# The bias of the first layer norm, added in ScalarE's copy of the turned tokens

### What does this kernel compute?

```python
mu = jnp.mean(x, axis=-1, keepdims=True)
var = jnp.mean((x - mu) ** 2, axis=-1, keepdims=True)
x_norm = (x - mu) / jnp.sqrt(var + LN_EPS) * ln_w + ln_b
q = _l2norm(split_heads(x_norm @ Wq))
k = _l2norm(split_heads(x_norm @ Wk))
v = split_heads(x @ Wv)              # v does not see ln_w and ln_b
...
align = jnp.einsum('bhtd,bhsd->bhts', q, k)
resonance = jax.nn.sigmoid((align - THRESH) * SHARP)
```

### What was edited?

Each block of turned tokens is copied out of PSUM twice by ScalarE: first with the norm's scale and bias applied per partition (`normT`, for q, k and the gate), then plain (`hT`, for v). The bias matmul of each quarter, `lnb_all` and `w_scaled` are gone; the semaphore counts of `setup` drop by one.

```diff
+            normT = scratch("normT", [P, TB])
-            w_scaled = scratch("w_scaled", [P, 2 * D + H])
-            lnb_all = scratch("lnb_all", [P, P])
...
                 wait(act, qkv_mm, b * SUB)
+                nc.scalar.activation(normT[:], UB, ACT.Identity, scale=col(V_LNW), bias=col(V_LNB)).then_inc(normT_ready, 1)
                 nc.scalar.activation(hT, UB, ACT.Copy).then_inc(hT_ready, 1)
...
             def project_qkv(b, turned):
-                pe.wait_ge(hT_ready, b + 1)
+                pe.wait_ge(normT_ready, b + 1)
                 if b == 0:
-                    pe.wait_ge(setup, 4)
+                    pe.wait_ge(setup, 3)
                 wait(pe, qk_copied, 4 * turned)
                 for j in range(SUB):
                     wait(pe, raw_ready, max(b * SUB + j - 1, 0))
-                    bank, h, n = (GB, OB)[j % 2], hT[:, j * P:(j + 1) * P], 2 * D + H
-                    nc.tensor.matmul(bank[:, 0:n], lnb_all[:], w_qkv[:, 0:n], start=True, stop=False)
-                    nc.tensor.matmul(bank[:, 0:n], h, w_scaled[:], start=False, stop=True)
-                    nc.tensor.matmul(bank[:, n:NQKV], h, w_qkv[:, n:NQKV], start=True, stop=True).then_inc(qkv_mm, 1)
+                    bank, r, n = (GB, OB)[j % 2], slice(j * P, (j + 1) * P), 2 * D + H
+                    nc.tensor.matmul(bank[:, 0:n], normT[:, r], w_qkv[:, 0:n], start=True, stop=True)
+                    if j == 0:
+                        pe.wait_ge(hT_ready, b + 1)
+                    nc.tensor.matmul(bank[:, n:NQKV], hT[:, r], w_qkv[:, n:NQKV], start=True, stop=True).then_inc(qkv_mm, 1)
...
             def norms(j0, j1):
-                    v.tensor_copy(lnb_all[:], col(V_LNB).to_broadcast([P, P])).then_inc(setup, 1)
...
             def set_up():
-                link(v.tensor_reduce(w_qkv[:, 2 * D:2 * D + H], gk_prod[:], AX_X, ALU.add))
-                v.tensor_scalar(w_scaled[:], w_qkv[:, 0:2 * D + H], col(V_LNW), None, ALU.mult).then_inc(setup, 1)
+                v.tensor_reduce(w_qkv[:, 2 * D:2 * D + H], gk_prod[:], AX_X, ALU.add).then_inc(setup, 1)
```

More of the change, by code:

```diff
@@ L302, in build @@
         hT_ready = sem("hT_ready")
+        normT_ready = sem("normT_ready")
         qkv_mm = sem("qkv_mm")
@@ L891, in gate_rows @@
                 if i == 0 and g == 0:
-                    pe.wait_ge(setup, 7)
+                    pe.wait_ge(setup, 6)
                 nc.tensor.matmul(GB[:], gm_a[:], qT[:, g, :], start=True, stop=False)
@@ L1197, in set_up @@
                 link(v.tensor_tensor(gk_prod[:], w_qkv[:, D:2 * D].rearrange("p (h d) -> p h d", d=HD), gk, ALU.mult))
-                link(v.tensor_reduce(w_qkv[:, 2 * D:2 * D + H], gk_prod[:], AX_X, ALU.add))
-                v.tensor_scalar(w_scaled[:], w_qkv[:, 0:2 * D + H], col(V_LNW), None, ALU.mult).then_inc(setup, 1)
+                v.tensor_reduce(w_qkv[:, 2 * D:2 * D + H], gk_prod[:], AX_X, ALU.add).then_inc(setup, 1)
             def gate_weights():
                 v.tensor_copy(gq16[:, 0:1], col(V_GQ)).then_inc(setup, 1)
-                dve.wait_ge(setup, 5)
+                dve.wait_ge(setup, 4)
                 link(v.tensor_tensor(gq_parts[:, 0:1], col(V_GQ), gq16[:, 0:1], ALU.subtract))
```

### Where does the old version spend its time?

One profiled execution on the slowest core, in us unless ns is written; L12 is line 12 of the kernel. 1 busy time (PEld: TensorE's weight loads), 2 busy tenths in 40 slices (PEclk: granted clock), 3 DMA queues, 4 the chain that ended last, 5 costly groups with the idle time before them and its releaser, 6 DMA issues.

```text
span 710.1 us, 15315 instructions
## 1 busy us (share of the span) xinstructions
PE 611.9 (86%) x5928; PEld 257.5 (36%) x5928; DVE 413.4 (58%) x1105; ACT 565.1 (80%) x663; POOL 164.6 (23%) x149
## 2 busy tenths in 40 slices
PE   3677999999999999999999999999999998148850
PEld 2553211112322344433333444423334444148740
DVE  6876284930552455437744566377355663767986
ACT  1578899999899999989989999899899996014520
POOL 1113000000013211200415312005143210053863
PEclk9999999999999999999999999999999999668985
DMA  8610001630025344430344534304444442059812
GB/s 321 233 44 31 30 9 19 237 141 1 9 63 165 120 124 124 152 94 1 108 139 140 158 117 136 107 1 124 129 134 145 125 135 85 0 165 335 321 42 56
DMA packets 47639, 82.02 MB, mean 116 GB/s; under 512 B 5456, under 2 KB 25168, under 8 KB 47568
## 3 DMA queue, kind: packets, MB, share of 16 engines
q1 hardware_dynamic: 45088, 76.31, 33.2%
q0 software_dynamic: 2048, 4.20, 2.1%
q10 hardware_dynamic: 432, 0.54, 0.3%
HBM read 64.59 MB, written 16.45 MB: 114 GB/s over the span
## 4 chain that ended last, share of the span: by engine, by line
PE 72%; DVE 12%; issue 6%; POOL 4%; ACT 4%; DMA 2%; POOLq 0%; DVEq 0%
PE AV L884 37%; PE GB L958 14%; PE S L870 7%; PE UO L870 3%; PE GB L905 2%; ACT res L754 2%; POOL work L658 2%; DVE gate_q L1551 1%; DVE coll L1268 1%; DVE work L1392 1%; PE GB L953 1%; POOL xs_dram L632 1%; POOL res L646 1%; PE UO L850 1%; PE GB L894 1%
## 5 line engine op out<-in xcount | busy, mean ns | idle before, releaser
L754 ACT ACTIVATE res<-S 128x1024 f32<-128x1024 f32 x348 | 349.1, 1066 | 23.2 <-PE S L870 11.2
L884 PE MATMUL AV<-res,vg 128*8 128x512 f32 x2048 | 304.5, 596 | 1.8 <-DVE coll L1268 1.8
L754 ACT ACTIVATE res<-UO 128x1024 f32<-128x1024 f32 x164 | 175.1, 1067 | 8.3 <-PE S L870 6.7
L658 POOL TENSOR_TENSOR work<-work 128x512 f32<-128x512 f32 x64 | 81.5, 1275 | 280.2 <-DVE work L1392 278.8
L870 PE MATMUL S<-qT,kT 32*128 32x512 f16 x696 | 103.8, 386 | 2.4 <-ACT res L754 2.0
L1385 DVE TENSOR_SCALAR work<-GB,scl 128x512 f32<-128x512 f32 x55 | 44.5, 809 | 63.3 <-PE GB L958 61.3
L958 PE MATMUL GB<-xT,gu_ring 128*128 128x128 f16 x1044 | 74.0, 221 | 6.0 <-DVE gate_q L1551 2.3
L870 PEld LDWEIGHTS S<-qT,kT 32*128 32x128 f16 x696 | 25.8, 91 | 143.9 <-ACT res L754 91.7
L729 ACT ACTIVATE work<-work,scl 128x512 f32<-128x512 f32 x64 | 46.8, 732 | 37.4 <-DVE work L1385 30.3
L632 POOL DMA_INDIRECT xs_dram<-xrow,slot x32 | 32.4, 1013 | 188.7 <-issue 145.6
L958 PEld LDWEIGHTS GB<-xT,gu_ring 128*128 128x128 f16 x1044 | 59.1, 98 | 25.8 <-issue 17.4
(11 more groups left out here) (256 smaller groups left out, 694.0 us busy)
## 6 DMA issues: line engine op xcount, KB each, us to landing
gu_ring<-gu_dram SPq DMA_DIRECT2D x48, 512.0 KB, 3.4
dn_ring<-dn_dram SPq DMA_DIRECT2D x52, 256.0 KB, 2.9
work<-in_gu SPq DMA_DIRECT2D x8, 512.0 KB, 10.7
gu_dram<-gu_ring SPq DMA_DIRECT2D x8, 512.0 KB, 2.6
kT<-gu_dram SPq DMA_DIRECT2D x8, 512.0 KB, 6.3
ys_dram<-work SPq DMA_DIRECT2D x45, 64.0 KB, 2.7
work<-in_down SPq DMA_DIRECT2D x8, 256.0 KB, 11.3
dn_dram<-dn_ring SPq DMA_DIRECT2D x8, 256.0 KB, 2.9
```

Of the source, the lines that this page charges most:

```text
L658: nc.gpsimd.tensor_tensor(hid[u % 2], prod[u % 2], sg[u % 2], ALU.mult).then_inc(hid_ready, 1)
L754: nc.scalar.activation(res[:, k % 2, 2 * half:2 * half + 2, :].rearrange("p h t -> p (h t)"), score_banks(i, k, half).rearrange("p h t -> ...
L884: mm = nc.tensor.matmul(AV[32 * j:32 * j + HD, :], vg[:, s, G * g + j, :], res[:, k % 2, j, :], start=s == 0, stop=s == ST - 1)
```

### How fast was the old version?

| what | value |
|---|---|
| time, median of 3 | 712.57 us (710.4 to 712.69) |
| span of the profiled execution | 710.1 us |
| TensorE (PE) busy | 611.9 us, 86% |
| ScalarE (ACT) busy | 565.1 us, 80% |
| VectorE (DVE) busy | 413.4 us, 58% |
| GpSimd (POOL) busy | 164.6 us, 23% |

### What was expected?

Behind the first 60 us TensorE and ScalarE are both full, so the opening's gains should last. 0.2 + 2.2 + 0.4 + 1.0 = 3.8 us, less 0.4, gives 3.4 us: 709.2 us, between 706.8 and 712.0 us.

### What happened to the run time?

Change in run time: -0.3%.

| | time, median | ratio to before, 95% interval |
|---|---|---|
| before | 711.3 us (20 runs) | |
| with the change | 709.57 us (20 runs) | 0.997 (0.9962 to 0.9978) |

So the change makes the kernel 0.3% faster, 2.1 us by the ratio (1.6 to 2.7 us). The profiled execution has a span of 707.0 us, ScalarE is busy for 567.5 us (+2.4) and TensorE for 607.5 us (-4.4).

What follows compares the result with a forecast made beforehand.

Steps and rivals of the forecast that it cites:

- Spread of the bias off VectorE's chain, 0.2 us: Opening, VectorE's chain: spreading the bias over 128 columns lies on the chain, 0.23 us, and its removal gains 0.2 us.
- Block 0, 2.2 us: Block 0's projection: four bias matmuls on the chain, 3.1 us, less 0.9 us for work running before the clock rises.
- Block 1, nothing: Block 1: removed bias matmuls give nothing, as ScalarE waits for VectorE's 5.8 us chain; it only starts earlier by block 0's gain.
- Block 2, net 1.0 us: Block 2's projection: bias matmuls behind ScalarE's first copy count, the second quarter being late as well; net about 1.0 us.
- Block 3, net 0.4 us: Block 3's projection: two bias matmuls of 0.46 us behind ScalarE's first copy count, against the extra copy; net 0.4 us.
- Low clock, 0.4 us off: Taken from the summed gain: longer idle stretches of TensorE may bring the low clock more often, 0.4 us.
- The way to the other side, the low clock through blocks 2 and 3 and 714.8 us: Blocks 2 and 3: matmuls 1.34 instead of 0.69 us, plus 2.4 us extra copies; slower by over 0.3%: chance 0.06.

### Why was the prediction right in the time and too high in the gain?

The forecast was 709.2 us from a base of 712.57 us, so a gain of 3.4 us; the time was 709.57 us beside a base of 711.3 us, a gain of 2.1 us (1.6 to 2.7 us). That the time came within 0.4 us is in part luck: the base, the median of three runs, was 1.3 us above that of twenty, about as much as the gain was overrated by. The mechanism was right in blocks 0, 1 and 3 and wrong in block 2.

The main cause of the gain is block 0: its four bias matmuls stand on the chain of waits, between VectorE's first tokens and the squares that VectorE's next chain waits for. In the kernel before its projection runs from 12.63 to 19.74 us, after the change from 12.64 to 17.84 us. With the change in block 0 alone the kernel took 710.02 us, 1.4 us less by the ratio (0.6 to 2.2 us); in blocks 1 to 3 alone it took 710.86 us, 0.5 us less, which isn't told from none.

Point by point (a block's stretch is the time from the end of turning its tokens to the start of the last copy of its projection; there are two traces of the changed kernel, a first and a second):

- **Spread of the bias off VectorE's chain, 0.2 us.** It came off (the tokens are turned from 10.68 instead of 10.85 us on), but the first copy of the change takes 773 ns where the plain one took 593 ns: scale and bias are read per partition. The forecast priced the new copy like the plain one. Net gain zero: the projection starts at 12.64 instead of 12.63 us.
- **Block 0, 2.2 us.** Right for the chain in block 0. The first pair of traces shows 1.91 us. When the clock rises in this block differs from execution to execution (the last copy of block 0 starts at 19.77, 20.12 and 20.51 us in three traces with the bias matmuls, and at 17.30 to 18.30 us in five without); the means, 20.13 and 17.81 us, are 2.3 us apart, the shorter VectorE chain included. Not all of it reaches the end: the change in block 0 alone gained 1.4 us.
- **Block 1, nothing.** Right. TensorE's saving there goes into its wait for GpSimd; the lead stays 1.9 us (the high parts start at 25.33 instead of 27.24 us).
- **Block 2, net 1.0 us. This step failed.** At the full clock the stretch takes 6.52 us with the bias matmuls (kernel before with six extra matmuls in TensorE's idle time) and 6.26 us with the change: 0.26 us. Two pairs of 0.46 us are taken out, and 0.67 us come in (0.18 us for scale and bias, 0.49 us for the extra copy). The forecast gave the bias matmuls credit for the second quarter being late (its copy at 41.85 us); that lateness was the low clock's. With the extra matmuls, at the high clock, the stretch was 0.7 us shorter with all bias matmuls in place (6.52 instead of 7.21 us).
- **Block 3, net 0.4 us.** Right in kind, 0.26 us in size (6.52 to 6.26 us in both traces of the change).
- **Low clock, 0.4 us off.** Too little for one execution, too much for the other, about right on average. Block 2's tokens end up turned 17.6 us behind block 0's last copy in both traces of the change, and 17.15 us in that of before: 0.46 us lost, as the turning of the tokens ran at 1.2 GHz (1.10 instead of 0.64 us). The second turning of q and k did too (1.93 instead of 1.62 us), but the gap behind it shrank by as much (1.16 instead of 1.46 us). In block 2's projection one trace of the change lost another 1.4 us (7.67 us instead of 6.26), where the kernel before lost 0.7 us, and the other trace lost nothing. Beside the one trace of before that makes 1.2 us lost in the first and 0.2 us won in the second, on average 0.5 us.
- **The way to the other side, the low clock through blocks 2 and 3 and 714.8 us.** Block 2 had it in one trace of two; block 3 ran at the full clock in both (6.26 us). How its two terms make 714.8 us was not worked out.

For the first pair of traces the account is 1.91 (block 0) - 0.46 (turning at the low clock) - 0.46 (block 2, 7.67 instead of 7.21 us) - 0.09 (the next turning) + 0.26 (block 3) = 1.16 us, the lead at block 3's last copy. For the second trace of the change it is 1.47 - 0.46 + 0.95 - 0.01 + 0.26 = 2.21 us. The measured 2.1 us lies in between. Summed over the steps, 2.3 (block 0) + 0.26 (block 2) + 0.26 (block 3) - 0.5 (clock) = 2.3 us, beside 3.4 us in the forecast: most of the difference is block 2's 1.0 us.

From block 3's last copy to an early sigmoid it takes 20.9 to 21.1 us in five of eight traces, both of the change and that of before among them, and 21.6 to 22.4 us in the three in which the clock fell between 65 and 73 us. Behind that nothing is gained or lost by the change. From the same early sigmoid to ScalarE's last instruction but 99 it takes 474.7 to 474.8 us in seven of the eight (475.3 us in the other). From there to the end it takes 155.8 to 157.6 us, whatever the kernel, and the traces of the first pair happen to lie at the two ends: 1.8 us of the 3.16 us between their spans are this scatter.

With the change TensorE has less to do (607.5 instead of 611.9 us busy), and its mean granted clock over all executions is 0.947 instead of 0.954. Between 27 and 45 us it is low for 17.1 us in one trace of the change (27.4 to 44.5 us) and for 10.2 us in the other (28.2 to 38.4 us), before for 6.8 us. By the Trainium skill, page "TensorE: Matmul & The Clock Gate", section "Part 1: The HAM clock gate (the "warmup" mystery)", the throttled clock is the default and activity releases it. The runs agree in direction. Four extra matmuls behind block 1's projection and two in block 2 brought the mean clock of the changed kernel back to 0.955 and its ratio to 0.9957 (0.9943 to 0.9971), likely 1 us better than the change alone; the kernel before got no faster by them (1.0004, 0.9993 to 1.0014).

What stays open: how much of the gain the low clock takes on average. The means of all executions show that the change brings about 10 us more of it in the span. What they cost depends on where they fall, and one or two traces of each kernel don't tell that: the kernel before with the extra matmuls had a low stretch in block 3 instead of block 2 (7.30 us there instead of 6.52) and gained nothing.

### What carries over to other kernels?

Price a removed matmul only where it stands on the chain, and a late matmul by what made it late: if it ran at the low clock, the lateness is the clock's, and taking out its neighbour need not bring it back. When work moves from TensorE to ScalarE, find for each block which of the two ends last: here sixteen matmuls went and four of them gave about two thirds of the gain, since in the later blocks the extra copy pushed ScalarE's own queue on by 0.5 us and its operands by another 0.2 us. And compare the stretch between two events of the same block, not spans of single executions, when the effect is smaller than the scatter of the tail, and look at the mean clock of all executions before one trace's clock is taken for the kernel's.

### What did the runs show of the hardware?

- A copy of 128 x 512 f32 out of PSUM took 587 ns plain and 773 ns with scale and bias read per partition; behind another activation the plain one added 0.49 us to the chain.
- The same kernel had its clock low in different places of the opening in different executions: with the change from 20.6 to 24.0 and 27.4 to 44.5 us in one, from 21.4 to 24.8 and 28.2 to 38.4 us in the other. In block 1's projection it cost nothing (the lead stayed 1.9 us). In block 2's only the part behind ScalarE's first copy (at about 40 us) cost anything: 7.67 against 6.26 us.
- Over all executions the mean granted clock was 0.950 to 0.957 before and 0.943 to 0.952 with the change: removing matmuls from a stretch with idle time brought about 10 us more at the low clock (an estimate from the means).
- Six extra matmuls in idle stretches raised that mean to 0.955 with the change and to 0.957 before. In the one trace of the kernel before with them the low clock stood from 48.5 to 51.9 us instead of 6.8 us of 31 to 41 us, with no gain in time.
